# Splitting each batch's write of bfloat16 parts to scratch into one transfer for k and one for q

## What was changed

The write of a batch's parts becomes two transfers: parts 6 to 9 (k, 128 KB) first, then parts 0 to 5 (q, 192 KB), each with its own semaphores. `read_rows` now reads k's rows first, once k's write has landed, and then q's rows, once q's write has landed. Each kind has four semaphores, used in turn, in place of one per batch. ScalarE, which overwrites the parts tile two batches later, waits for both writes.

```diff
+        def wait_written(engine, kind, n):
+            engine.wait_ge(kind[n % 4], 16 * (n // 4 + 1))
...
-        written = [sem(f"written{n}") for n in range(NA)]
+        written = [sem(f"written{i}") for i in range(4)]
+        written_k = [sem(f"written_k{i}") for i in range(4)]
...
             def read_rows(n):
 
-                sp.wait_ge(written[n], 16)
-                for to, first, step in ((q_rows, 0, 2), (k_rows, Q_PARTS, 1)):
+                for to, first, step, there in ((k_rows, Q_PARTS, 1, written_k), (q_rows, 0, 2, written)):
+                    wait_written(sp, there, n)
                     sp.dma_start(to[0:QK_ROWS, n % NB, :, :], windows(n, first, step)).then_inc(stacked[n], 16)
...
                 sp.wait_ge(rep_done if n < NB else repx_done, n % NB + 1)
-                sp.dma_start(scratch[n].rearrange("s d (h t) -> (d h) s t", t=P),
-                             tile).then_inc(written[n], 16)
+                at = scratch[n].rearrange("s d (h t) -> (d h) s t", t=P)
+                sp.dma_start(at[:, Q_PARTS:PARTS, :], tile[:, Q_PARTS:PARTS, :]).then_inc(written_k[n % 4], 16)
+                sp.dma_start(at[:, 0:Q_PARTS, :], tile[:, 0:Q_PARTS, :]).then_inc(written[n % 4], 16)
...
             def hi_self(p):
                 act.wait_ge(sum_done, p + 1)
                 if p >= 2:
-                    act.wait_ge(written[p - 2], 16)
+                    wait_written(act, written_k, p - 2)
+                    wait_written(act, written, p - 2)
...
             def hi_cross(m):
                 if m >= 2:
-                    act.wait_ge(written[NB + m - 2], 16)
+                    wait_written(act, written_k, NB + m - 2)
+                    wait_written(act, written, NB + m - 2)
```

## The program it belongs to

```python
x = x + attn(layernorm(x), w_qkv, w_proj, b_proj)       # q, k rotated; softmax(q k^T / sqrt(8)) v
x = x + xattn(layernorm(x), ctx, ctx, mask, Wq, Wk, Wv, Wo)   # causal
x = x + ffn(layernorm(x), w_gate, w1, w3, w2)           # top 2 of 8 experts, silu(x w1) * (x w3), times w2
```

## The kernel as it stood

| what | value |
|---|---|
| median of 3 runs | 199.41 us |
| profiled execution: its own time, and span | 199.99 us, 198.3 us |
| PE, DVE, ACT, POOL busy share of the span | 92%, 74%, 54%, 46% |
| chain that ended last: `DMA scratch<-parts_x`, `DMA scratch<-parts`, `SPq L312`, `DMA k_rows<-scratch` | 13%, 10%, 6%, 4% |
| granted TensorE clock | full in all 40 slices |
| PE matmuls of L433 idle before them, put down to `DMA k_rows<-scratch` | 4.2 us |

### Its profile

One profiled execution on the slowest core, in us unless ns is written; L12 is line 12 of the kernel. 1 busy time (PEld: TensorE's weight loads), 2 busy tenths in 40 slices (PEclk: granted clock), 3 DMA queues, 4 the chain that ended last, 5 costly groups with the idle time before them and its releaser, 6 DMA issues.

```text
span 198.3 us, 5130 instructions
## 1 busy us (share of the span) xinstructions
PE 182.0 (92%) x1844; PEld 148.3 (75%) x1844; DVE 145.9 (74%) x426; ACT 107.8 (54%) x232; POOL 91.2 (46%) x144
## 2 busy tenths in 40 slices
PE   5899868989988998997999889999999999999993
PEld 2467536878876886885777668888888888888883
DVE  7599668689987887999899686976547555555554
ACT  8666575677767777675666776332263322232220
POOL 7344653654212224666767757294333333344200
PEclk9999999999999999999999999999999999999999
DMA  4825877665357765766764580000000001000001
GB/s 101 245 61 134 184 189 163 137 139 117 90 120 164 165 142 111 157 122 131 162 169 143 149 267 4 0 3 0 2 3 0 0 1 55 0 0 0 0 3 53
DMA packets 32850, 18.27 MB, mean 92 GB/s; under 512 B 22754, under 2 KB 31146, under 8 KB 32826
## 3 DMA queue, kind: packets, MB, share of 16 engines
q1 hardware_dynamic: 32682, 17.88, 38.3%
q10 hardware_dynamic: 144, 0.07, 0.1%
HBM read 11.35 MB, written 5.77 MB: 86 GB/s over the span
## 4 chain that ended last, share of the span: by engine, by line
PE 47%; DMA 27%; DVE 11%; SPq 7%; issue 4%; ACT 1%; POOL 1%; DVEq 0%; ACTq 0%; POOLq 0%
DMA scratch<-parts_x 13%; DMA scratch<-parts 10%; PE bank_t L515 6%; PE bank_r L515 6%; SPq L312 6%; DMA k_rows<-scratch 4%; PE bank_a L501 4%; PE bank_b L501 4%; PE bank_b L503 4%; PE bank_a L503 4%; PE bank_a L502 4%; PE bank_b L502 4%; PE bank_r L471 2%; DVE xn L827 2%; PE bank_a L433 2%
## 5 line engine op out<-in xcount | busy, mean ns | idle before, releaser
L835 DVE TENSOR_REDUCE neg_max<-bank_a 128x4 f32<-128x512 f32 x64 | 43.4, 685 | 9.7 <-PE bank_a L433 5.0
L767 ACT ACTIVATE probs<-bank_b 128x512 f32<-128x512 f32 x64 | 38.0, 594 | 9.7 <-PE bank_b L450 9.5
L433 PE MATMUL bank_a<-k_rows,q_rows 96*128 96x128 bf16 x256 | 24.7, 220 | 4.9 <-DMA k_rows<-scratch 4.2
L711 ACT ACTIVATE silu_sb<-bank_a 128x512 f32<-128x512 f32 x16 | 9.6, 598 | 33.7 <-PE bank_a L503 33.7
L1164 POOL TENSOR_SCALAR_AFFINE_SELECT probs<-probs 128x512 f32<-128x512 f32 x32 | 20.3, 638 | 11.2 <-ACT probs L767 11.1
L433 PEld LDWEIGHTS bank_a<-k_rows,q_rows 96*128 96x128 bf16 x256 | 17.0, 99 | 10.6 <-DMA k_rows<-scratch 6.8
L450 PE MATMUL bank_b<-q_rows,k_rows 96*128 96x128 bf16 x256 | 24.7, 219 | 0.2 <-DMA q_rows<-shift 0.2
L450 PEld LDWEIGHTS bank_b<-q_rows,k_rows 96*128 96x128 bf16 x256 | 18.3, 98 | 4.9 <-DMA q_rows<-shift 1.0
L1130 POOL TENSOR_SCALAR w_hi<-w_sb 128x512 fp32r<-128x512 f32 x14 | 8.6, 617 | 28.8 <-PE bank_b L503 28.6
L950 DVE TENSOR_TENSOR hid<-bank_a,silu_sb 128x512 f32<-128x512 f32 x16 | 11.0, 689 | 10.6 <-ACT silu_sb L711 10.5
L950 DVE TENSOR_TENSOR hid<-bank_b,silu_sb 128x512 f32<-128x512 f32 x16 | 11.1, 691 | 10.5 <-ACT silu_sb L711 10.5
(11 more groups left out here) (155 smaller groups left out, 414.6 us busy)
## 6 DMA issues: line engine op xcount, KB each, us to landing
q_rows<-scratch SPq DMA_DIRECT2D x16, 192.0 KB, 3.8
k_rows<-scratch SPq DMA_DIRECT2D x16, 192.0 KB, 4.3
w_sb<-in_L_ffn_w_dram SPq DMA_DIRECT2D x12, 256.0 KB, 3.4
scratch<-parts SPq DMA_DIRECT2D x8, 320.0 KB, 4.0
scratch<-parts_x SPq DMA_DIRECT2D x8, 320.0 KB, 4.5
q_rows<-fresh_rows SPq DMA_DIRECT2D x8, 72.0 KB
ctx_sb<-in_ctx_dram SPq DMA_DIRECT2D x1, 512.0 KB, 4.4
res<-in_x_dram SPq DMA_DIRECT2D x1, 256.0 KB, 3.4
```

Source lines behind the costliest of these rows:

```text
L433: mm = pe.matmul(bank[:, j * P:(j + 1) * P], q_rows[:, b, h, :], k_rows[:, b, h, :], start=(n < NB or j == 0), stop=(n < NB), skip_group_c ...
L711: act.activation(silu_sb[:, c, :], up_banks[c][0][:, :], ACT.Silu).then_inc(silu_done, 1)
L767: act.activation(probs[:, u % PR, :], bank_b[u % 2][:, :], ACT.Exp, scale=SCALE)\
L835: dve.tensor_reduce(neg_max[:, n % 2, g * GH:(g + 1) * GH], bank_a[u % 2][:, :].rearrange("p (h k) -> p h k", h=GH), AX.X, ALU.max, negate ...
```

## Expected

The prediction took a loop on SyncE's one queue to bound the kernel from about 34 to 87 us. Nine rounds gaining 0.25 us each give 2.2 us, so 199.4 - 2.2 = 197.2 us, range 194.8 to 200.4 us.

## On the chip

Faster: a run takes 1.1% less time than it did.

| | before | after |
|---|---|---|
| median, 20 runs each | 199.37 us (197.42 to 200.19) | 196.77 us (196.04 to 199.2) |
| ratio, 95% interval | 1 | 0.9888 [0.9866, 0.991] |
| span of the profiled execution | 198.3 us | 194.8 us |
| PE busy | 182.0 us, 92% | 181.6 us, 93% |

The account below looks back on a forecast made before the run.

Parts of the forecast that it names:

- The loop on the queue bounds the kernel from 34 to 87 us, and no engine is full: From about 34 to 87 us, a loop on SyncE's one queue sets the pace: landing, two reads' issues, next write; 6.10 us shown.
- The experts are untouched: The experts behind attention were taken as unchanged, so the whole 2.2 us gain comes off 199.4 us.
- q's write, issued 0.6 us later but smaller, lands when the single write did: In each round, q's 192 KB, behind k's 128 KB in the same queue, lands when the single 320 KB write did.
- the case for a slower kernel: q's write lands 0.4 us later, k's read slows it another 0.4; rounds 0.2 us longer, 201.2 us; slower had chance 0.17.
- The sum: Nine rounds on SyncE's queue, 0.25 us gained in each, 2.2 us in all: 199.4 - 2.2 = 197.2 us.
- a round at 5.85 us: Nine rounds of the queue's loop take 52.7 us, 5.85 us each; without one read's issue, 5.25 us.
- The floor of the engines: Behind the last write, with no loop on the queue, a batch still takes some 5.3 us, so engines are close behind.
- 0.25 us for each of nine rounds: The part of each queue round's 0.6 us saving counted as arriving: 9 x 0.25 = 2.2 us.
- At most 0.6 us of a round, and the engines take the rest: Each queue round loses one read's issue, 0.6 us, at most 5.4 us over nine; engines close behind let only part arrive.

## Looking back

### Why the forecast of a small gain came out

The forecast was 197.2 us, 2.2 us less than before. Measured were 196.77 us over 20 runs, 2.6 us less by the medians, a ratio of 0.9888 [0.9866, 0.991].

**The main cause.** Before, a loop on SyncE's queue set the pace of attention: a batch's write lands, two reads are issued at 0.6 us each, and only then goes the next write. The change lets k's read be issued, and its data start, while q's write is still in flight. That shortens the round enough for PE to take over, at 5.50 us a batch in the middle of the stage. Runs show it from both sides. With the two writes kept but both awaited ahead of both reads, PE's pace (the mean distance of a batch's products with v over seven batches from about 58 us on) went back to 5.81 us (5.85 before, 5.41 with the change). With the reads also in their old order it was 5.83 us, and the kernel no faster than before, ratio 1.0073 [1.003, 1.0116], of which a part is a lower clock in three of its executions. With the wait for each batch's write taken away altogether, the ratio was 0.9863 [0.9809, 0.9918], not to be told from the change's, with the same 5.50 us from one batch's products to the next and the same 5.41 us over seven. What the runs don't separate is the issue taken off the round from k's read starting sooner: the overlap brings both.

**"The loop on the queue bounds the kernel from 34 to 87 us, and no engine is full": right.** From 34 to 87 us PE was busy for 48.93 of 53 us before and 50.98 after, though in single stretches, as 65 to 70.9 us, it was full in the kernel before too. The chain of the kernel before had 27% DMA and 7% queue, and the changed one has 4% and 1%. The products with v, before:

```profile
58.15 1.06 PE L471 MATMUL bank_r<-probs,v_aug 128*9 128x128 f32 x32
...
99.12 1.06 PE L471 MATMUL bank_r<-probs,v_aug 128*9 128x128 f32 x32
```

and after:

```profile
57.63 1.06 PE L477 MATMUL bank_r<-probs,v_aug 128*9 128x128 f32 x32
...
95.48 1.06 PE L477 MATMUL bank_r<-probs,v_aug 128*9 128x128 f32 x32
```

Seven batches took 40.97 us and now take 37.85 us. So 3.1 of the 3.5 us by which the span got shorter arose here; 0.5 us came earlier, nearly all of it in the one batch ahead of these, and the part behind gave back 0.1 us. The gain is won earlier than it is seen on PE. Up to 52 us the products did not move: they stood at 35.50 and 52.37 us before and stand at 35.42 and 52.30 us with the change, and with the wait left out they take as long (36.06 to 52.92 us). But the queue's first three rounds took 19.11 us before and 16.39 after, 2.7 us less, and its next six 34.94 and 33.44 us, only 1.5 us less. PE's 3.6 us from 52 us on are more than those 1.5, so they draw on the lead of the first three. The experts are untouched, as forecast. The profiled execution of the kernel before took 199.99 us, 0.6 us above its median, which is most of why the spans differ by more than the medians do.

**"q's write, issued 0.6 us later but smaller, lands when the single write did": right for cross-attention.** By the medians, q's parts landed 0.57 + 3.9 = 4.5 us after the first issue, as the 320 KB did. For self-attention's batches they landed sooner (a flight of 2.7 us for 192 KB, 4.0 us for 320 KB), which the forecast did not have. This is also why the case for a slower kernel did not come about: it took the flight of 192 KB from the reads (4.3 us) and not from the write, and it added 0.4 us for contention that did not show; the two made q's landing 0.8 us too late. The Trainium skill, in the page "DMA: Bandwidth & Descriptors", section "Anatomy of one DMA — SWDGE (gpsimd) path", gives a transfer about 2.0 us of fixed time plus its bytes at 436 GB/s. That is a fit for transfers issued by GpSimd, and those here are issued by SyncE; by it, as an estimate, 192 KB would fly only 0.3 us less than 320 KB, and q's parts would land 0.3 us later than the single write. Here the median flight of cross-attention's parts fell by more, 0.6 us, from 4.5 to 3.9 us.

**The sum: the right mechanism, its terms mis-sized.** It took a round at 5.85 us, from the first of nine writes to the last landing, and so left the last round's two reads out (the nine flights ran from 3.88 to 5.74 us, not only 4.04 to 4.76 as in the one stretch read); from the first to the tenth write it is (88.45 - 34.40) / 9 = 6.01 us. With the change it was 5.54 us (34.68 to 84.51 us): 0.9 us less in each of the first three rounds, more than the 0.6 us put as the most, and 0.25 us less in each of the next six. The floor of the engines was put at some 5.3 us, read from the output projections behind the last write; PE's real pace in the middle of the stage is 5.50 us. And the gain, 0.25 us for each of nine rounds, was a guess between nothing and 0.6: the queue gained 4.2 us over nine rounds, 0.47 us each, and PE kept 3.6 us of it, 0.40 us each. Too little was counted for a round: 2.2 us in all, against 2.6 by the medians and 3.5 between the two traces. That the guess came close is in part luck.

**"At most 0.6 us of a round, and the engines take the rest": right in kind.** The queue waited 22.6 us for parts to land between 34 and 94 us before and 7.1 us after, while its waits for ScalarE's shift went from 3.5 to 9.0 us. Now the queue follows the engines.

**What stays open.** Reading k's rows first with the old single write gave a ratio of 0.9966 [0.9924, 1.0008] and a pace of 5.82 us, so the order of the reads by itself holds a small share at most by the trace, and up to two thirds of the gain by the times. With q written and read first the ratio was 0.9889 [0.9824, 0.9955], as with the change, but the one trace has a pace of 5.64 us at the full clock, half of the gain: q's 192 KB sent first took 4.6 us to land (median), k's 128 KB sent first 3.4 us. So the overlap may need a first transfer that lands early. And one 8 KB transfer more in each round cost 2.5% (1.0249 [1.0186, 1.0311]), though the round of the queue grew by only 0.1 us in its trace, from 5.82 to 5.92 us; most of that loss lay ahead of 60 us, and its cause is open.

### What to carry to other kernels

When the chain of waits runs in a ring through one queue (landing, issues, next write), ask which issue can be done during the flight: cutting a transfer in two pays only where the first half's landing lets useful work go out before the second's, and cut but awaited together it gained nothing here (ratio 1.0073 with the old order of reads). It seems best to send first the piece that lands early: one trace, with the larger one first, had only half of the gain in pace. The Trainium skill, "DMA: Bandwidth & Descriptors", section "Rules for kernel authors", advises to coalesce many small transfers and puts the bound of mostly overhead at 64 KB; the pieces here, 128 and 192 KB, lie above it, and without the overlap cutting them did not pay either. Size such a gain by the pace that the engines keep without the wait, from a kernel that takes the wait away or a stretch in which nothing waits: here 5.50 us a batch in the middle of the stage, which left less than the 0.6 us that the overlap takes off the queue. And count the rounds on the queue, not on the engines: here the engines showed the gain of the first rounds only later.

### What the runs showed of the hardware

The size of a write set only a part of its flight. By medians of eight, cross-attention's parts took 3.4 us with 128 KB and 3.9 us with 192 KB in the changed kernel and 4.5 us with 320 KB in the kernel before, and self-attention's 2.3, 2.7 and 4.0 us. But the same single write of 320 KB had a median of 4.5 us in the kernel before, 4.0 us with k's rows read first and 3.8 us with the waits left out. The one of 192 KB took 3.9 us as the second piece and 4.6 us as the first. In single rounds of the changed kernel two writes issued 0.57 us apart (74.01 and 74.58 us) both took 3.4 us, with 128 and 192 KB. So what else is under way, and when, seems to matter as much as a write's bytes; that is a reading of these rows and was not tested by itself.

An issue on SyncE's queue took 0.50 to 0.53 us for the two halves of the write in most rounds of cross-attention, 0.59 us for a read of 192 KB and 0.33 to 0.35 us for 8 KB, and now and then much longer: 1.39 us for the single write at 65.29 us in the kernel before, 1.03 us for the first half of the write at 65.10 us with both writes awaited, and 1.89 us for q's read at 64.60 us with k's rows read first. What held these was not found.
